# Gates of the last pair: layout, turning and taking spread over three steps

### What does this kernel compute?

```python
top_probs, top_idx = jax.lax.top_k(probs, 2)
top_probs = top_probs / jnp.sum(top_probs, axis=-1, keepdims=True)
dispatch = jnp.sum(one_hot(top_idx, n_experts) * top_probs[..., None], axis=-2)
hidden = silu(einsum('bsd,edh->bseh', x, w1)) * einsum('bsd,edh->bseh', x, w2)
expert_out = einsum('bseh,eho->bseo', hidden, w3)
out = h + einsum('bseo,bse->bso', expert_out, dispatch)
```

### Which lines change?

The layout of column `j` is in step 105 + j, its turning one step later and its taking two steps later; before, all three were in step 108 + j. The taking moves ahead of `weigh` in ScalarE's step. The ring of layout buffers has three in place of two (and one more for the second term), and VectorE waits for the turning of one column further back. The sums of pair 6 move from steps 119, 120, 121, 122 to 121, 122, 122, 123.

```diff
-GATES = 108
+GATES = 105
...
-        + [[112, 113, 114, 115], [119, 120, 121, 122], [124, 125, 126, 127]])
+        + [[112, 113, 114, 115], [121, 122, 122, 123], [124, 125, 126, 127]])
...
-        gated_route = [sb(f"gated_route{n}", [P, PIECE, PIECES]) for n in range(3)]
+        gated_route = [sb(f"gated_route{n}", [P, PIECE, PIECES]) for n in range(4)]
...
                 if 0 <= g - 1 < GROUPS_ALL:
                     copy_hidT(g - 1)
+                if 0 <= s - GATES - 2 < COLS:
+                    take_gates(s - GATES - 2)
...
                 for m, q in sums_at(s):
                     if m not in PIECED:
                         weigh(m, q)
-                if 0 <= s - GATES < COLS:
-                    take_gates(s - GATES)
...
-                wait(dve, "gates_ps_ready", j - 1)
+                wait(dve, "gates_ps_ready", j - 2)
                 wait(dve, "route_gated", 3 * j)
-                there, gated = gated_route[j % 2][:, :, :], gated_route[2][:, :, :]
+                there, gated = gated_route[j % 3][:, :, :], gated_route[3][:, :, :]
...
-                    mm = te.transpose(piece_place(j)[0:PIECES, n * P:(n + 1) * P], gated_route[j % 2][:, n, :], ident[:, :])
+                    mm = te.transpose(piece_place(j)[0:PIECES, n * P:(n + 1) * P], gated_route[j % 3][:, n, :], ident[:, :])
...
-                if 0 <= s - GATES < COLS:
-                    turn_gates(s - GATES)
+                if 0 <= s - GATES - 1 < COLS:
+                    turn_gates(s - GATES - 1)
```

### What did one profiled run look like?

The page is one execution under the profiler, slowest core; times in us unless marked ns, Lnnn a source line. Parts: engine busy times, 40 slices in busy tenths (PEclk is TensorE's granted clock), DMA queues, the critical chain, the costliest instruction groups (busy, mean ns, idle before and its releaser), DMA issues.

```text
span 782.9 us, 13961 instructions
## 1 busy us (share of the span) xinstructions
PE 640.1 (82%) x4059; PEld 534.8 (68%) x4059; DVE 477.1 (61%) x1322; ACT 353.7 (45%) x774; POOL 503.8 (64%) x537
## 2 busy tenths in 40 slices
PE   5786787787899989999989898999858787666548
PEld 3365554575589768967887688678857787666538
DVE  5745645675536876786668657855775873555430
ACT  2121223143445566655655466545735574454420
POOL 4361046766772677777777777777777777777143
PEclk9958688697989999998989999989997988878655
DMA  3499304242373446446544654364426457433122
GB/s 79 97 182 351 154 28 118 67 140 68 100 206 100 100 111 178 139 104 157 128 126 118 144 141 134 94 159 105 132 66 148 114 155 171 100 86 74 28 71 57
DMA packets 169200, 94.52 MB, mean 121 GB/s; under 512 B 99551, under 2 KB 153207, under 8 KB 169129
## 3 DMA queue, kind: packets, MB, share of 16 engines
q1 hardware_dynamic: 152728, 67.65, 33.1%
q0 software_dynamic: 15616, 25.59, 12.3%
q10 hardware_dynamic: 784, 0.39, 0.2%
HBM read 45.40 MB, written 48.18 MB: 120 GB/s over the span
## 4 chain that ended last, share of the span: by engine, by line
PE 50%; DVE 25%; issue 9%; ACT 7%; DMA 5%; POOL 3%; ACTq 0%; SPq 0%; DVEq 0%; POOLq 0%
PE h_ps L1593 7%; PE wide_ps L1381 7%; PE y_ps L1614 5%; PE hidT_ps L1606 4%; DVE twice_y L1298 3%; PE turn_ps L1571 3%; PE wide_ps L1401 2%; PE wide_ps L1504 2%; POOL rows_scratch L674 2%; ACT sums L860 2%; PE wide_ps L1387 2%; DMA hx<-xi_scratch 2%; PE wide_ps L1449 1%; DMA xi_scratch<-xi 1%; PE wide_ps L1450 1%
## 5 line engine op out<-in xcount | busy, mean ns | idle before, releaser
L674 POOL DMA_INDIRECT rows_scratch<-z_parts,place x224 | 224.4, 1002 | 121.4 <-issue 65.5
L691 POOL DMA_INDIRECT sums<-y_scratch,place x192 | 185.0, 963 | 74.0 <-issue 57.0
L1298 DVE SCALAR_TENSOR_TENSOR twice_y<-tanh,h_ps 128x256 f32<-128x256 f32 (+1 forms) x194 | 80.5, 415 | 83.1 <-ACT tanh L818 65.1
L1593 PE MATMUL h_ps<-w_hi,rowsT 128*128 (+1 forms) x388 | 121.2, 337 | 12.1 <-DVE hid_all L1300 12.1
L1593 PE MATMUL h_ps<-w_lo,rowsT 128*128 (+1 forms) x388 | 109.3, 305 | 0.0
L1614 PE MATMUL y_ps<-w_sb,hidT_all 128*128 (+1 forms) x776 | 107.3, 286 | 1.8 <-ACT twice_y L833 1.8
L1614 PEld LDWEIGHTS y_ps<-w_sb,hidT_all 128*128 128x128 f32 (+1 forms) x776 | 104.4, 209 | 3.5 <-issue 3.4
L1593 PEld LDWEIGHTS h_ps<-w_hi,rowsT 128*128 128x128 f32 (+1 forms) x388 | 81.9, 211 | 20.8 <-issue 17.4
L818 ACT ACTIVATE tanh<-h_ps 128x256 f32<-128x256 f32 (+1 forms) x194 | 69.4, 387 | 40.3 <-PE h_ps L1593 36.0
L1300 DVE SCALAR_TENSOR_TENSOR hid_all<-twice_y,h_ps 128x256 f32<-128x256 f32 (+1 forms) x194 | 81.6, 421 | 6.6
L1571 PE MATMUL turn_ps<-ident,rows_all 128*128 128x128 f32 (+1 forms) x388 | 65.8, 297 | 21.4 <-DMA rows_all<-rows_scratch 14.6
(11 more groups left out here) (350 smaller groups left out, 1110.3 us busy)
## 6 DMA issues: line engine op xcount, KB each, us to landing
rows_all<-rows_scratch SPq DMA_DIRECT2D x84, 256.0 KB
y_scratch<-twice_y SPq DMA_DIRECT2D x84, 128.0 KB
rows_scratch<-tanh SPq DMA_DIRECT2D x3, 3276.0 KB
xi_scratch<-xi SPq DMA_DIRECT2D x16, 256.0 KB, 2.7
hx<-xi_scratch SPq DMA_DIRECT2D x14, 256.0 KB
rows_scratch<-z_parts,place POOLq DMA_INDIRECT x224
out<-sums SPq DMA_DIRECT2D x56, 64.0 KB
x_in<-in_x SPq DMA_DIRECT2D x26, 128.0 KB
```

Of the source, the lines that this page charges most:

```text
L674: gp.indirect_dma_start(rows_dram[n], bass.IndirectOffsetOnAxis(ap=place[m % RING][:, r, j:j + 1], axis=0), z_parts[m % 2][:, j // 2, j % ...
L691: gp.indirect_dma_start(y_of[r][apart(m)][:, j // 2, j % 2, :], None, y_dram[m % 3][0:GROUPS[m] * GROUP * width(m), :], bass.IndirectOffse ...
L1298: ve.scalar_tensor_tensor(twice[0:w, j, :], tanh[0:w, j, :], 1.0, halves[:, j, 0, :], ALU.add, ALU.mult).then_inc(S["twice_done"], 1)
L1593: mm = te.matmul(h_ps[0:w, j * 256:(j + 1) * 256], rowsT[g % 2][:, j * w:(j + 1) * w], w12[:, bass.ds(experts[g][j], 1), :, :].rearrange(" ...
```

### How long did it take before?

| | before |
|---|---|
| time, median of three runs | 781.26 us |
| the profiled execution's own time | 784.67 us |
| its span | 782.9 us |
| TensorE, matmul busy | 640.1 us (82%) |
| GpSimd busy | 503.8 us (64%) |
| VectorE busy | 477.1 us (61%) |
| ScalarE busy | 353.7 us (45%) |
| granted TensorE clock, share of full speed | 0.862 |

### What happened to the run time?

The edit saved 2.8% of the run time.

| | before | after |
|---|---|---|
| time, median of four runs | 780.56 us | 758.56 us (757.23 to 760.84) |
| ratio to before | | 0.9718 (95% interval 0.968 to 0.9756) |
| the profiled execution's own time | 784.67 us | 760.84 us |
| its span | 782.9 us | 759.1 us |
| TensorE, matmul busy | 640.1 us | 622.3 us |

What follows compares the result with a forecast made beforehand. Steps were taken as bound by TensorE waiting for VectorE's same-step layout; afterwards GpSimd, free at 728.1, would bound the final gather. 781.3 - 24.6 = 756.7, so 757 us, range 753 to 767.

Steps and rivals of the forecast that it cites:

- The main cause: Loop steps of the last stretch: TensorE waits for gates VectorE lays out last in the same step, 33.2 us in 16 waits.
- The size of the gain: Ahead of the final gather: GpSimd's idle 24.6 us, until 752.70, goes away; what follows the gather stays as it is.
- the steps with gates: First four loop steps counted, from 664: 3.4 us each (2.7 plus the turning) instead of 5.4.
- the steps with sums: The next four loop steps, with gates and sums: 5.3 us each, VectorE's own work; the first took 8.1 before.
- the three behind these: The three loop steps after those with sums: 3.4 us each.
- the last first projection: Start of the last group's first projection, after the summed steps: at 709 instead of 729.98.
- The last rows: The last group's stored rows, which the final gather waits for: stored at about 722, before GpSimd is free.
- slack: Between the last stored rows, about 722, and GpSimd being free at 728.1: 6 us left over.
- the floor that GpSimd sets: Start of the final gather: at 728.1, when GpSimd is free, and bound by GpSimd from then on.
- The upper edge of the range: Whole kernel: 767 us, if the steps with sums take near 7 us.
- The way to lose that was named: TensorE stays at its lower clock: steps about 6 us, gather back at about 755, 784 us; chance of slower 0.02.
- the forecast's low edge: Whole kernel: 753 us, if the final sums also run at a higher clock.

### Why the forecast of 757 us held, and which of its terms did not

**The main cause, as forecast.** The forecast said that the steps were held back by TensorE waiting, at the end of each step, for gates that VectorE had laid out last in that same step. The runs show it. In the profiles that wait fell from 33.2 us to 1.0 us and the time from 780.56 to 758.56 us. With the early start and the moved sums kept but all three parts in one step again, the kernel took 777.30 us and TensorE waited 21.7 us. With only the layout moved one step ahead it took 759.41 us, the whole gain. The hand-over from VectorE to TensorE is the one that mattered; splitting only the one from TensorE to ScalarE left 772.03 us.

**The size of the gain, as forecast.** The forecast put it at 24.6 us, the time for which GpSimd had stood idle ahead of the final gather, because GpSimd's own work, the gathers of the pair before the last, would then be the bound. The final gather's start moved by 23.9 us and the stretch behind it stayed at 30.2 to 30.3 us; the medians differ by 22.0 us, and the ratio's interval (0.968 to 0.9756) stands for 19 to 25 us. That GpSimd is the bound was shown by leaving out 16 of its gathers: 741.85 us with the change, 782.50 us (before: 782.34 in the same runs) without it.

**The terms that were mis-sized: the steps.** The forecast let the steps with gates start at 664, took 3.4 us for each of them, 5.3 for each of the four in which an earlier pair is summed as well (the steps with sums) and 3.4 for each of the three behind these, which put the last first projection at 709. Measured were 661.69, then 3.0, 3.8 and 4.3 us (12.90 / 3), and 701.79. The 5.3 was put down to VectorE's own work. In the four steps with sums VectorE was busy for 16.27 of 30.50 us before and for 13.72 of 15.33 us after, which is 4.1 and 3.4 us a step. The last rows were put at 722, 13 us behind the last first projection and with 6 us of slack. Their copy began at 708.54; with the 3.31 us from that copy to the final gather (709.28 to 712.59) that were measured where 16 gathers were left out and GpSimd had to wait for these rows, they lay stored at about 711.9, an estimate, and GpSimd was free at 728.48, so the slack was over 16 us. None of this reached the time, because the floor that GpSimd sets lay above it. Any steps that stored the rows before GpSimd was free would have given the same time, so the near hit says nothing for the lengths of the steps. Without that floor the gather would have started with the stored rows, 6 us sooner by the forecast's own numbers and over 16 us sooner by the measured ones.

**The upper edge of the range does not follow from its terms.** The forecast's range ended at 767 us, a figure tied to steps with sums of near 7 us. Four steps longer by 1.7 us each put the stored rows at 728.8, 0.7 us behind the 728.1 at which GpSimd was thought free, and the time at about 757.4 us; 767 takes steps of over 9 us.

**The way to lose that was named** was a clock that stays low, with steps of 6 us. It did not come: the granted clock was 0.90 and 0.72 of full speed in the steps with gates and with sums before, and 1.00 in both after.

**On the end of the span.** TensorE runs its final sums at 0.50 of full speed after the change as before, though it reaches them after 26.79 us of idling now and after 3.19 us before; the forecast's low edge, sums at a higher clock, did not come either.

### What carries over to other kernels?

When one engine's last work of a loop step feeds another's last work of the same step, put one step between them, and see first which hand-over the engine that sets the pace waits for: here one of two carried the whole gain. Before summing the waits that go away, look for who comes next: the time at which the next engine in line is free of its own work caps the gain, and here the idle time in front of its first instruction told that cap. It does so only where that engine did not wait earlier too: with the 16 gathers left out of both kernels, GpSimd was idle for 31.8 us at that place before the change, yet the change gained 40.7 us (782.50 - 741.85), as GpSimd had also waited 13.1 us on the way. A wait behind the last step of the loop is harmless until the work behind it joins the path to the end, as it did where the layout and the sums kept their old steps: the gates were laid out so late that the final sums waited for them.

### What did the runs show of the hardware?

Taking the waits away sped up the matmuls as well. In the four steps with sums TensorE's matmuls took 13.55 us in place of 19.71, at a granted clock of 1.00 in place of 0.72. Eight first projections took 1.71 us in two of these steps before (683.95 and 692.05), at the lower of TensorE's two levels (1.2 GHz, granted clock 0.50), and 0.94 us in the first of them after (673.56), at the full one (2.4 GHz); at 680.83 and 684.82 they took 1.42 us at a granted clock of 1.00, so their length is not the clock's alone. Over the span TensorE's busy time went with its waits: 640.1 us before, 640.2 with all three parts in one step again, 622.3 after the change, and 619.4 with only the layout moved one step ahead.

The Trainium skill, "TensorE: Matmul & The Clock Gate", Part 1, says that the throttled state is the default and that activity releases it. The trace agrees in part. The granted clock was 0.57 from 655.00 to 658.70 and 1.00 from 658.70 to 673.56, with TensorE busy throughout (3.70 of 3.70 us, then 14.86 of 14.86); it was 1.00 from 701.79 to 708.54 and 0.52 in the 26.79 us of idling that followed. But in the final sums TensorE was busy for 20.71 of 20.72 us, from 735.32 to 756.04, at a granted clock of 0.50, and for as long at the same clock before the change; why it stayed there, no run here shows.

One of GpSimd's gathers of pair 6 occupies it for 0.94 to 1.20 us with 0.30 us between two: 32 of them set the start of this kernel's last stage. The data land later than the row of a gather ends. The fourth of the final gathers, first in the timeline and then in the chain after:

```profile
732.46 1.11 POOL L703 DMA_INDIRECT sums<-y_scratch,piece_from  x1 [0.30 <-issue]
...
732.46 2.73 DMA sums<-y_scratch,piece_from
```

TensorE's first final sum follows at 735.32, 2.9 us from the start of a row that is 1.11 us long. The Trainium skill, "Perfetto Trace Analysis", DMA Instruction — SWDGE (GPSIMD), says that such a row ends when the descriptors are generated and not when the data have moved; these two numbers agree.
